# A delta-rule recurrence on one Trainium2 core: state updates on quarters of TensorE's array, read-outs summed by TensorE

## The chip, the cores and the metric

The kernel runs on one core of a Trainium2 chip. The core has a matrix engine (TensorE, PE in the profile; its weight loads are PEld), a vector engine (VectorE, DVE), a scalar engine (ScalarE, ACT), GpSimd (POOL) and SyncE (SP), which here issues most DMAs. Each engine has its own queue of instructions and waits on semaphores. TensorE writes into PSUM, and VectorE and ScalarE read from there. The metric is the device time of one execution in microseconds; the kernel before takes 3509.99 us.

## The reference

One decoder layer on x of 32 sequences x 256 tokens x 256 channels, in float32: a recurrent attention, a cross attention and a mixture of eight experts, each with a residual and a layer norm. The change concerns the recurrent attention. For each sequence and each of 16 heads it keeps a 16 x 16 state S and runs over the 256 tokens:

```python
def step(S, xs):
    r_t, w_t, k_t, v_t, a_t, b_t = xs
    sa = jnp.einsum('bhij,bhj->bhi', S, a_t)
    S = S * jnp.exp(w_t)[:, :, None, :] + sa[..., None] * b_t[:, :, None, :] + v_t[..., None] * k_t[:, :, None, :]
    o_t = jnp.einsum('bhij,bhj->bhi', S, r_t)
    return (S, o_t)
```

## The kernel before, in words

The program has stages with a barrier between: `project` (all products of x with weights; it ends with six coefficients a, b, k, v, w, r for every token, head and channel, stored to `coef_d` in HBM), `scan` (the recurrence), `attend`, `experts` and `finish`. The change touches `scan`, and in `project` only how the coefficients are stored.

In `project` SP stores, for each of 32 sequences, two halves of 128 tokens: in its queue stand the load of x, the bonus stores, the gate stores and then the coefficient stores (`store`, `store_coef`). ACT waits for these stores (`stored`) before it writes the next sequence's key into the same buffer.

In `scan` the 128 partitions are 32 sequences x 4 groups of heads. A partition holds 4 heads of 16 x 16, or 1024 numbers, in two halves h = 0, 1 of 512 (eight rows i of each head), and each half has a PSUM bank, `state[h]`. Decay is folded into the coefficients, so that the state is only added to within a block of TB = 8 steps. Step t, for each half:

- DVE multiplies the state with a (`prod`) and sums over j, which gives u (in `ou`).
- POOL multiplies u with b, which gives `z[h]`; it also makes `x[h]` = v times k for the next step (`outer_kv`).
- PE adds x and then subtracts z into `state[h]`: a 128x128 matmul with the identity `ident`, and one with its negative `nident`, both of 512 columns.
- In the first step of a block (k = 0) DVE also multiplies the state with the block's decay (`kept`), and PE writes that back first.

The output o is the sum over j of the state times r. For even steps DVE gets it with u: one product of 1024 (`two`, with r of the step before and a of this one), and one sum over both. For odd steps DVE only multiplies (`read`, into `r_prod`), and PE sums the 16 values of j by 16 accumulating identity matmuls (`sum_r`, 256 columns for the four odd steps of a block) during the following block, one to two of them per half step by the table `PART`. ACT copies the sums out of PSUM and stores the block's outputs.

PE's queue has, for half 0 and then half 1: wait for DVE to have read the state, [kept], wait for x, x, wait for z, z, one or two summing matmuls. SP loads a block's six coefficients with one DMA when DVE is through with the block before the last, and POOL waits for them at k = 4 (`prepare`). All engines run a loop over pairs of blocks (`steps`), with the first and last pair written out.

Of the kernel before, what the change touches and what calls it, by code (L numbers as in the profile page):

```python
# [31 lines left out]
A_, B_, K_, V_, W_, R_ = range(NC6)  # L32
# [14 lines left out]
def decoder_kernel(nc, d, out):  # L47

    ctx = ExitStack()
    with ctx:  # L50
# [3 lines left out]
        coef_d = dram("coef_d", (B, Q, T, NC6 * G))  # L54
# [19 lines left out]
        project(nc, d, ident, coef_d, bg_d)  # L74
        reuse_semaphores(nc, mark)
        scan(nc, d, ident, nident, coef_d, o_d, w13, s_w13)
# [43 lines left out]
def project(nc, d, ident, coef_d, bg_d):  # L120
    ctx = ExitStack()
    with ctx:
# [109 lines left out]
        with nc.Block() as block:  # L232
# [95 lines left out]
            def _(act):  # L328
# [66 lines left out]
                def rows(b, s, i, more, prev, cur, tail):  # L395
# [6 lines left out]
                    if cur:  # L402
                        act.wait_ge(stored[s], (i + 1) * 32)
                        wait(act, rr_ok, (b - 1) * TT)
                        leave_key(b, s, 0)
# [14 lines left out]
            def _(sp):  # L420
# [31 lines left out]
                def store_coef(b, s):  # L452
                    for t in range(TT):
# [7 lines left out]
                        sp.dma_start(coef_d[bass.ds(b, 1), :, t * P:(t + 1) * P].rearrange("o q t f -> t (o q) f"),  # L461
                                     coef[:, s, t].rearrange("p q n g -> p q (n g)")).then_inc(stored[s], 16)
# [14 lines left out]
                for s in range(2):  # L477
                    for done in (stored[s], g_st[s], bonus_st[s]):
                        sp.wait_ge(done, 32 * (B // 2 + 1))

            @block.vector
            def _(dve):
                dve.memset(wa_b[:], 0.0).then_inc(zeroed, 1)
                dve.memset(x_t[:, :, :, 0:1], 0.0).then_inc(zeroed, 1)
                for s in range(2):
                    dve.sem_inc(stored[s], 32)
# [82 lines left out]
                def rows(b, s, i, more, prev, cur, tail):  # L569
# [8 lines left out]
                    if prev:  # L578
                        dve.wait_ge(stored[1 - s], (i + s) * 32)
# [102 lines left out]
def scan(nc, d, ident, nident, coef_d, o_d, w13, s_w13):  # L682
# [3 lines left out]
    with ctx:  # L686
# [14 lines left out]
        coef = sb("sc_coef", [P, RING * NC6, G])  # L701
# [3 lines left out]
        prod = sb("sc_prod", [P, 2, 2, W])  # L705
        r_prod = sb("sc_r_prod", [P, 2, D, TB // 2, 2, GH])
        U_AT = RING
        ou = sb("sc_ou", [P, RING + 1, HQ, 2, IH])
        state = [ctx.enter_context(nc.psum_tensor(f"sc_state{i}", [P, W], F32)) for i in range(2)]
        o_p = [ctx.enter_context(nc.psum_tensor(f"sc_o_p{i}", [P, 512], F32)) for i in range(2)]  # L710
        ld, stored = both("ld"), both("stored")
        a_ok, prod_ok, u_ok, kept_ok, z_ok, x0_ok, x_ok, s_ok = (both(n) for n in "a prod u kept z x0 x s".split())
        prep_ok, o_m, o_ok = sem("c_prep"), sem("c_o_m"), sem("c_o")
        w13_v = d["L0_ffn_moe_w13"].rearrange("e k n -> (e k) n")
        assert NE * CC == NBK // 2
        coef_v = coef_d.rearrange("b q t f -> (b q) t f")
        o_v = o_d.rearrange("b q t g -> (b q) t g")

        def slot(r, n):

            return (r % RING) * NC6 + n
# [22 lines left out]
        with nc.Block() as block:  # L744
            @block.sync
            def _(sp):
                def load(row, s):
                    sp.dma_start(coef[:, s * TB * NC6:(s + 1) * TB * NC6].rearrange("p (t n) g -> p t (n g)", t=TB),
                                 coef_v[:, bass.ds(row, TB)]).then_inc(ld[s], 16)

# [1178 lines left out]
```

## Time and profile before

| | |
|---|---|
| median of 3 runs | 3509.99 us (3507.96 to 3516.02) |
| the profiled execution | 3511.97 us, span 3510.4 us |
| mean granted TensorE clock | 0.973 |
| PE busy | 3159.6 us, 90% of the span |
| DVE busy | 2479.9 us, 71% |
| POOL busy | 1933.1 us, 55% |
| ACT busy | 969.9 us, 28% |

The shares are means over all stages. By the lines of the instructions, `project` lies at 0 to 478 us, `scan` at 478 to 1736 us, `attend` until about 2660, `experts` until about 3470, and `finish` in the last 41 us. In a row of the timeline, x2 or x16 behind the shapes says how many records in a row are merged into it: an f32 matmul is two records (two passes through the array), so the add of one x is a row with x2. A shape such as 64*128 64x480 is the array's rows and columns in use, and the partitions and columns of the moving operand.

### The profile page before, as it was taken

How to read it: one execution, taken by the hardware profiler on the slowest of the kernel's cores; microseconds unless marked ns; L12 is line 12 of the kernel's file. 1: busy time of each engine (PE TensorE's matmuls, PEld its weight loads, DVE VectorE, ACT ScalarE, POOL GpSimd, SP SyncE). 2: the span in 40 equal slices, each digit the busy share in tenths (PEclk: the TensorE clock that was granted, in tenths of full speed). 3: DMA queues.
4: the chain of work that ended last, by engine and by line, in shares of the span. 5: the costliest groups of instructions: out<-in, count | busy, mean ns of one | idle time of the engine just before them, and what ended most of it. 6: DMA issues, size and time to landing. Idle time of an engine off the chain costs nothing. (4 is left out here: it accounts for less than half of the span.)

```text
span 3510.4 us, 48963 instructions
## 1 busy us (share of the span) xinstructions
PE 3159.6 (90%) x13398; PEld 1894.8 (54%) x13399; DVE 2479.9 (71%) x4326; ACT 969.9 (28%) x2134; POOL 1933.1 (55%) x1967
## 2 busy tenths in 40 slices
PE   7999969999999999999768888888868999999992
PEld 6888834444444444444335555555544666666661
DVE  5888879999999999999657788787862222222226
ACT  5888820000000000000035555555531111111111
POOL 4666578888888888888533445445432222222220
PEclk9999989999999999999879999999988999999996
DMA  4455531112111111121222233233222333333336
GB/s 123 165 185 169 177 127 48 48 48 75 48 48 48 69 48 48 48 75 48 64 75 78 84 111 95 80 102 102 84 86 51 45 46 45 45 45 46 45 45 201
DMA packets 248174, 282.59 MB, mean 81 GB/s; under 512 B 71488, under 2 KB 225600, under 8 KB 244032
## 3 DMA queue, kind: packets, MB, share of 16 engines
q1 hardware_dynamic: 200640, 222.12, 20.1%
q0 software_dynamic: 25728, 34.75, 5.9%
q10 hardware_dynamic: 21760, 25.17, 2.1%
q8 instruction: 21, 0.34, 0.0%
q14 instruction: 25, 0.20, 0.0%
HBM read 153.64 MB, written 128.33 MB: 80 GB/s over the span
## 5 line engine op out<-in xcount | busy, mean ns | idle before, releaser
L790 POOL TENSOR_TENSOR sc_z<-sc_ou,sc_coef 128x512 f32<-128x512 f32 x510 | 538.2, 1055 | 187.6 <-DVE sc_ou L806 187.6
L856 PE MATMUL sc_state<-sc_z,nident 128*128 128x512 f32 x1020 | 544.7, 616 | 40.8 <-POOL sc_z L790 40.1
L769 POOL TENSOR_TENSOR sc_x<-sc_coef 128x512 f32<-128x512 f32 x512 | 540.2, 1055 | 10.1 <-DMA sc_coef<-coef_d 10.1
L856 PE MATMUL sc_state<-sc_x,ident 128*128 128x512 f32 x1024 | 525.3, 595 | 19.0 <-POOL sc_x L769 18.8
L1784 POOL DMA_INDIRECT x_d<-e_y,e_to x136 | 212.0, 1559 | 597.5 <-ACT e_y L1765 575.6
L806 DVE TENSOR_REDUCE sc_ou<-sc_prod 128x64 f32<-128x1024 f32 x510 | 486.7, 954 | 17.5
L1799 DVE COPY e_h_t<-e_ht_p 128x512 f32<-128x512 f32 x136 | 94.1, 692 | 418.4 <-PE e_ht_p L1730 418.4
L856 PEld LDWEIGHTS sc_state<-sc_z,nident 128*128 128x128 f32 x1020 | 174.2, 188 | 359.1 <-POOL sc_z L790 290.8
L907 ACT COPY sc_ou<-sc_o_p 128x128 f32<-128x128 f32 x64 | 13.9, 269 | 1258.9 <-PE sc_o_p L861 1258.9
L839 DVE TENSOR_TENSOR sc_prod<-sc_state,sc_coef 128x1024 f32<-128x1024 f32 x256 | 312.8, 1222 | 48.9 <-DMA o_d<-sc_ou 16.5
L861 PEld LDWEIGHTS sc_o_p<-sc_r_prod,ident 128*128 128x128 f32 x1024 | 194.6, 190 | 212.2 <-issue 208.3
L861 PE MATMUL sc_o_p<-sc_r_prod,ident 128*128 128x256 f32 x1024 | 292.2, 379 | 0.4 <-issue 0.4
L1722 PE MATMUL e_gate_p<-w,e_x_t 128*128 x544 | 257.3, 596 | 1.8 <-DVE e_x_t L1794 1.8
L1737 PE MATMUL e_y_p<-w,e_h_t 128*128 x1088 | 257.5, 380 | 0.9 <-DVE e_h_t L1799 0.9
L1611 POOL TENSOR_TENSOR k_own<-k_t,own 128x480 f32<-128x480 f32 x64 | 62.2, 991 | 352.9 <-DVE k_t L1492 352.9
L1722 PE MATMUL e_up_p<-w,e_x_t 128*128 x544 | 256.0, 593 | 0.0
L856 PEld LDWEIGHTS sc_state<-sc_x,ident 128*128 128x128 f32 x1024 | 194.8, 191 | 94.3 <-issue 47.6
L1446 DVE TENSOR_REDUCE mx<-sc_p 128x8 f32<-128x960 f32 x128 | 148.0, 1156 | 124.8 <-PE sc_p L1148 121.7
L1737 PEld LDWEIGHTS e_y_p<-w,e_h_t 128*128 128x128 f32 x1088 | 196.3, 190 | 22.7 <-issue 1.7
L832 DVE TENSOR_TENSOR sc_prod<-sc_state,sc_coef 128x512 f32<-128x512 f32 x254 | 175.0, 689 | 43.0 <-PE sc_state L856 43.0
L1765 ACT ACTIVATE e_y<-e_y_p,e_to 128x256 f32<-128x256 f32 x136 | 64.4, 473 | 486.4 <-PE e_y_p L1737 479.4
L1806 DVE TENSOR_TENSOR e_h<-e_up_p,e_h 128x512 f32<-128x512 f32 x136 | 94.1, 692 | 142.5 <-PE e_up_p L1722 142.5
(246 smaller groups left out, 5510.5 us busy)
## 6 DMA issues: line engine op xcount, KB each, us to landing
coef_d<-coef SPq DMA_DIRECT2D x64, 768.0 KB, 4.4
sc_coef<-coef_d SPq DMA_DIRECT2D x32, 1536.0 KB, 6.1
e_x<-xs_d SPq DMA_DIRECT2D x136, 128.0 KB, 2.0
bg_in<-bg_d SPq DMA_DIRECT2D x32, 512.0 KB, 4.0
m_send_row<-x_d SPq DMA_DIRECT2D x64, 256.0 KB
x_in<-in_x_dram SPq DMA_DIRECT2D x32, 256.0 KB, 5.2
bg_d<-gate SPq DMA_DIRECT2D x64, 128.0 KB, 1.7
bg_d<-bonus SPq DMA_DIRECT2D x64, 128.0 KB, 3.9
```

The lines of the kernel that those rows point to most:

```text
L769: ins = pool.tensor_tensor(wide(x[:, r % 2, h]), by_i(coef[:, slot(r, V_)].rearrange("p (h f i) -> p h f i", h=HQ, f=2)[:, :, h]), by_j(co ...
L790: pool.tensor_tensor(wide(z[:, h]), by_i(ou[:, U_AT, :, h]), by_j(coef[:, slot(r, B_)]), ALU.mult).then_inc(z_ok[h], 1)
L806: return dve.tensor_reduce(dst, src, AX.X, ALU.add)
L832: dve.tensor_tensor(wide(prod[:, h, 1]), wide(state[h][:]), by_j(coef[:, slot(r, A_)]), ALU.mult).then_inc(a_ok[h], 1)
L839: dve.tensor_tensor(prod[:, h], state[h][:].unsqueeze(1).broadcast_to([P, 2, W]), by_j(two, 2 * HQ), ALU.mult).then_inc(prod_ok[h], 1)
L856: return pe.matmul(state[h][:], weights[:], src, start=start, stop=True, skip_group_check=True)
L861: last = pe.matmul(o_p[s][:, 0:TB // 2 * G], ident[:], r_prod[:, s, j].rearrange("p n f g -> p (n f g)"), start=j == 0, stop=j == D - 1)
L1446: dve.tensor_reduce(m, view, AX.X, ALU.max).then_inc(S["mx"], 1)
L1722: last = pe.matmul(bank[:], x_t[:, s, c], w13[:, bass.ds(e * (CC * 2 * MD) + (c * 2 + half) * MD, MD)], start=c == 0, stop=c == CC - 1)
L1737: last = pe.matmul(y_p[s][:, 0:C], h_t[:, s, m], w2[:, bass.ds(e * MC + m, 1)].rearrange("p o n -> p (o n)"), start=m == 0, stop=m == MC - 1)
L1784: pool.indirect_dma_start(x2_d, bass.IndirectOffsetOnAxis(to[:, m, 0:1], 0), y[:, s], None, compute_op=ALU.add).then_inc(added, 16)
L1799: dve.tensor_copy(h_t[:, s], ht_p[:]).then_inc(ht_ok, 1)
```

## The change

Five things are different in `scan`:

- **Quarters.** An add of x or z is two matmuls, each on a 64x64 quarter of the array (`quarters`). z uses the two quarters on the diagonal (rows 0 to 63 to columns 0 to 63, and 64 to 127 to 64 to 127), x the two others. For that the x of PSUM partitions 0 to 63 has to lie in SBUF partitions 64 to 127 and the other way round; so k and v are kept apart from the other coefficients (`kv_d`, `kv`) and are loaded with the two halves of the partitions exchanged. The kept state is still a 128x128 matmul.
- **Order in PE's queue.** z of half 1 of the step before, x of half 0, sums, z of half 0, x of half 1, sums.
- **Waits.** z waits for the end of the x matmuls of its half (`x_in`), and x at k = 0 for the end of the kept matmul (`kept_in`); a semaphore step (`passed`) stands ahead of each.
- **Read-outs.** Every step's state times r goes to `r_prod` by one DVE product of 512, and PE sums all eight steps of a block: 16 matmuls of 512 columns. ACT copies 128x256 twice a block. Nothing of the output goes through DVE's sum any more.
- **DVE's order** in each half step: product with a, product with r, then the sum.

In `project` each coefficient store becomes two, one to `coef_d` and one to `kv_d`, and in `scan` each load becomes three.

```diff
-A_, B_, K_, V_, W_, R_ = range(NC6)
+A_, B_, W_, R_, K_, V_ = range(NC6)
+NC4 = 4
...
-                        sp.dma_start(coef_d[bass.ds(b, 1), :, t * P:(t + 1) * P].rearrange("o q t f -> t (o q) f"),
-                                     coef[:, s, t].rearrange("p q n g -> p q (n g)")).then_inc(stored[s], 16)
+                        for dst, part in ((coef_d, slice(0, NC4)), (kv_d, slice(NC4, NC6))):
+                            sp.dma_start(dst[bass.ds(b, 1), :, t * P:(t + 1) * P].rearrange("o q t f -> t (o q) f"),
+                                         coef[:, s, t, :, part].rearrange("p q n g -> p q (n g)")).then_inc(stored[s], 16)
...
+                    for half in range(2):
+                        there, here = slice((1 - half) * HP, (2 - half) * HP), slice(half * HP, (half + 1) * HP)
+                        sp.dma_start(kv[here, s * TB * NKV:(s + 1) * TB * NKV].rearrange("p (t n) g -> p t (n g)", t=TB),
+                                     kv_v[there, bass.ds(row, TB)]).then_inc(ld[s], 16)
...
                             for h in range(2):
                                 dve.wait_ge(s_ok[h], t)
-                                if summed:
...
-                                else:
...
+                                dve.tensor_tensor(wide(prod[:, h]), wide(state[h][:]), by_j(coef[:, slot(r, A_)]),
+                                                  ALU.mult).then_inc(a_ok[h], 1)
+                                read((r - 1) % RING, h).then_inc(prod_ok[h], 1)
+                                dve.wait_ge(a_ok[h], t)
+                                dve.tensor_reduce(u[:, :, h], prod[:, h].rearrange("p (h i j) -> p h i j", h=HQ, j=D),
+                                                  AX.X, ALU.add).then_inc(u_ok[h], 1)
...
-                def add(h, src, start=False, weights=ident):
-                    return pe.matmul(state[h][:], weights[:], src, start=start, stop=True, skip_group_check=True)
+                def quarters(h, src, weights, crossed, start=False):
+
+                    for to in range(2):
+                        row = 1 - to if crossed else to
+                        rows = slice(row * HP, (row + 1) * HP)
+                        last = pe.matmul(state[h][to * HP:(to + 1) * HP], weights[rows, row * HP:(row + 1) * HP], src[rows],
+                                         start=start, stop=True, skip_group_check=True)
+                    return last
...
-                        last = pe.matmul(o_p[s][:, 0:TB // 2 * G], ident[:], r_prod[:, s, j].rearrange("p n f g -> p (n f g)"),
+                        last = pe.matmul(o_p[s][:], ident[:], r_prod[:, s, j].rearrange("p n f g -> p (n f g)"),
...
+                def add_z(h, t):
+                    pe.wait_ge(z_ok[h], t)
+                    pe.wait_ge(x_in[h], t)
+                    pe.sem_inc(passed, 1)
+                    quarters(h, z[:, h], nident, False).then_inc(s_ok[h], 1)
+
+                def add_x(h, t, i, s, k):
+                    pe.wait_ge(prod_ok[h], t)
+                    if k == 0:
+                        pe.wait_ge(kept_ok[h], at(pe, i * 2 + s))
+                        pe.matmul(state[h][:], ident[:], kept[:, h], start=True, stop=True, skip_group_check=True).then_inc(kept_in[h], 1)
+                        pe.wait_ge(kept_in[h], at(pe, i * 2 + s))
+                    pe.wait_ge(x_ok[h], t)
+                    pe.sem_inc(passed, 1)
+                    quarters(h, x[:, k % 2, h], ident, True).then_inc(x_in[h], 1)
...
+                            if not (first and r == 1):
+                                add_z(1, at(pe, i * RING + r - 1))
+                            add_x(0, t, i, s, k)
+                            if sums:
+                                sum_r(1 - s, sums[0])
+                            add_z(0, t)
+                            add_x(1, t, i, s, k)
+                            if sums:
+                                sum_r(1 - s, sums[1])
```

PE's queue in the loop of `scan`, the first two steps of a block, before (the second half of k = 0, then k = 1; `sc_o_p` is the summing matmul):

```order
L856 MATMUL sc_state<-sc_kept,ident 128x512
L856 MATMUL sc_state<-sc_x,ident 128x512
L856 MATMUL sc_state<-sc_z,nident 128x512
L882 REGISTER_ALU
L856 MATMUL sc_state<-sc_x,ident 128x512
L856 MATMUL sc_state<-sc_z,nident 128x512
L861 MATMUL sc_o_p<-sc_r_prod,ident 128x256
L856 MATMUL sc_state<-sc_x,ident 128x512
L856 MATMUL sc_state<-sc_z,nident 128x512
L861 MATMUL sc_o_p<-sc_r_prod,ident 128x256
```

and the same place in the changed kernel (x2 is the two quarters of one add):

```order
L888 MATMUL sc_state<-sc_kept,ident 128x512
L863 MATMUL sc_state<-sc_x,ident 64x512 x2
L863 MATMUL sc_state<-sc_z,nident 64x512 x2
L863 MATMUL sc_state<-sc_x,ident 64x512 x2
L870 MATMUL sc_o_p<-sc_r_prod,ident 128x512
L863 MATMUL sc_state<-sc_z,nident 64x512 x2
L863 MATMUL sc_state<-sc_x,ident 64x512 x2
L870 MATMUL sc_o_p<-sc_r_prod,ident 128x512
```

The z of one half moved behind the sums and next to the x of the other half, and a 128x128 matmul of twice the columns now stands between each two pairs of quarters.

DVE's queue in the loop, one step with the single and one with the double product, before:

```order
L832 TENSOR_TENSOR sc_prod<-sc_state,sc_coef 128x512
L806 TENSOR_REDUCE sc_ou<-sc_prod 128x4x8
L811 TENSOR_TENSOR sc_r_prod<-sc_state,sc_coef 128x16x32
L839 TENSOR_TENSOR sc_prod<-sc_state,sc_coef 128x1024
L806 TENSOR_REDUCE sc_ou<-sc_prod 128x2x4x8
L839 TENSOR_TENSOR sc_prod<-sc_state,sc_coef 128x1024
L806 TENSOR_REDUCE sc_ou<-sc_prod 128x2x4x8
```

and in the changed kernel, both halves of every step:

```order
L841 TENSOR_TENSOR sc_prod<-sc_state,sc_coef 128x512
L825 TENSOR_TENSOR sc_r_prod<-sc_state,sc_coef 128x16x32
L845 TENSOR_REDUCE sc_u<-sc_prod 128x4x8
L841 TENSOR_TENSOR sc_prod<-sc_state,sc_coef 128x512
L825 TENSOR_TENSOR sc_r_prod<-sc_state,sc_coef 128x16x32
L845 TENSOR_REDUCE sc_u<-sc_prod 128x4x8
```

The double products and sums are gone, and the read-out moved from behind the sum to ahead of it.

## Rows read from the trace of the kernel before

**Rows 1.** Stretches of project and scan: us, busy us of PE, PEld, DVE, ACT, POOL.
```profile
60.00:478.00 418.00, 396.61 (x1773) 325.76 (x1771) 354.07 (x902) 329.65 (x781) 252.53 (x369) 0.98 0.53 177
478.00:1728.00 1250.00, 1207.22 (x3168) 577.81 (x3169) 1148.14 (x1338) 13.45 (x62) 1058.72 (x1053) 1.00 0.14 52
```

**Rows 2.** Line 856: records, ns min/median/max, first and last start.
```profile
L856 PE MATMUL sc_state<-sc_z,nident x1020: 592/592/697, 484.7 to 1724.9; 128*128 128x512 f32 x170
```

**Rows 3.** Waits from 600 to 1700 us: total us, times, longest.
```profile
PEld sc_state L856 <- POOL sc_z L790: 251.3, 368, 1.4
...
POOL sc_z L790 <- DVE sc_ou L806: 166.1, 226, 2.1
```

**Rows 4.** Timeline of two steps in scan: start us, length us, what, idle before.
```profile
1003.88 1.06 POOL L790 TENSOR_TENSOR sc_z<-sc_ou,sc_coef 128x512 f32<-128x512 f32 x1
...
1004.13 0.69 DVE L832 TENSOR_TENSOR sc_prod<-sc_state,sc_coef 128x512 f32<-128x512 f32 x1 [0.37 <-PE sc_state L856]
...
1004.85 0.69 DVE L806 TENSOR_REDUCE sc_ou<-sc_prod 128x32 f32<-128x512 f32 x1
1004.89 1.06 POOL L769 TENSOR_TENSOR sc_x<-sc_coef 128x512 f32<-128x512 f32 x1
...
1005.21 1.02 PE L856 MATMUL sc_state<-sc_z,nident 128*128 128x512 f32 x2
1005.46 0.68 DVE L811 TENSOR_TENSOR sc_r_prod<-sc_state,sc_coef 128x512 f32<-128x512 f32 x1
...
1006.27 1.23 DVE L839 TENSOR_TENSOR sc_prod<-sc_state,sc_coef 128x1024 f32<-128x1024 f32 x1
1006.29 0.41 PEld L856 LDWEIGHTS sc_state<-sc_x,ident 128*128 128x128 f32 x2
1006.50 1.02 PE L856 MATMUL sc_state<-sc_x,ident 128*128 128x512 f32 x2
...
1007.53 1.22 DVE L806 TENSOR_REDUCE sc_ou<-sc_prod 128x64 f32<-128x1024 f32 x1
...
1008.83 1.05 POOL L790 TENSOR_TENSOR sc_z<-sc_ou,sc_coef 128x512 f32<-128x512 f32 x1 [0.45 <-DVE sc_ou L806]
...
1009.94 1.13 PE L856 MATMUL sc_state<-sc_z,nident 128*128 128x512 f32 x2 [0.27 <-POOL sc_z L790]
...
1011.10 0.69 DVE L832 TENSOR_TENSOR sc_prod<-sc_state,sc_coef 128x512 f32<-128x512 f32 x1
```

**Rows 5.** Timeline of PE in attend, with matmuls of other shapes.
```profile
2010.35 1.89 PE L1166 MATMUL a_p<-x_t,w_q 128*128 128x256 f32 x8
2012.08 1.04 PE L1159 MATMUL pt_p<-ident,pr 128*120 128x128 f32 x8
...
2018.44 1.07 PE L1180 MATMUL num_p<-p_t,v_own 120*32 120x256 f32 x16
2019.33 1.05 PE L1185 MATMUL den_p<-p_t,one 120*32 120x256 f32 x16
2020.30 2.00 PE L1136 MATMUL a_p<-w_o,z_t 128*128 128x256 f32 x8
2022.23 1.07 PE L1148 MATMUL sc_p<-k_own,q_t 64*128 64x480 f32 x4
2023.23 0.95 PE L1136 MATMUL c_p<-router,x_t 128*128 128x8 f32 x7
```

**Rows 6.** Timelines of PE and of SP where scan ends and attend begins.
```profile
1726.31 7.14 PE L861 MATMUL sc_o_p<-sc_r_prod,ident 128*128 128x256 f32 x32 [0.40 <-issue]
...
1738.11 0.43 SPq L1081 DMA_DIRECT2D w_v<-in_L_xattn_Wv_dram  x1
```

**Rows 7.** Waits from 60 to 478 us, of ACT and of SP's queue.
```profile
ACT coef L377 <- DMA coef_d<-coef: 65.9, 30, 2.7
...
SPq L445 <- DVE gate L559: 200.8, 34, 7.2
```

**Rows 8.** DMA issues: count, KB each, median us from issue to landing.
```profile
coef_d<-coef SPq DMA_DIRECT2D x64, 768.0 KB, 4.4
sc_coef<-coef_d SPq DMA_DIRECT2D x32, 1536.0 KB, 6.1
```

More of the change, by code:

```diff
@@ L477, in _ @@
                 for s in range(2):
-                    for done in (stored[s], g_st[s], bonus_st[s]):
+                    sp.wait_ge(stored[s], 64 * (B // 2 + 1))
+                    for done in (g_st[s], bonus_st[s]):
                         sp.wait_ge(done, 32 * (B // 2 + 1))
@@ L700, in scan @@
         RING = 2 * TB
-        coef = sb("sc_coef", [P, RING * NC6, G])
+        HP = P // 2
+        NKV = NC6 - NC4
+        coef = sb("sc_coef", [P, RING * NC4, G])
+        kv = sb("sc_kv", [P, RING * NKV, G])
         x = sb("sc_x", [P, 2, 2, W])
@@ L704, in scan @@
         kept = sb("sc_kept", [P, 2, W])
[L705 to L708, printed above, removed]
+        prod = sb("sc_prod", [P, 2, W])
+        r_prod = sb("sc_r_prod", [P, 2, D, TB, 2, GH])
+        u = sb("sc_u", [P, HQ, 2, IH])
+        o = sb("sc_o", [P, 2, TB, HQ, 2, IH])
         state = [ctx.enter_context(nc.psum_tensor(f"sc_state{i}", [P, W], F32)) for i in range(2)]
-        o_p = [ctx.enter_context(nc.psum_tensor(f"sc_o_p{i}", [P, 512], F32)) for i in range(2)]
+        o_p = [ctx.enter_context(nc.psum_tensor(f"sc_o_p{i}", [P, TB * G], F32)) for i in range(2)]
         ld, stored = both("ld"), both("stored")
-        a_ok, prod_ok, u_ok, kept_ok, z_ok, x0_ok, x_ok, s_ok = (both(n) for n in "a prod u kept z x0 x s".split())
-        prep_ok, o_m, o_ok = sem("c_prep"), sem("c_o_m"), sem("c_o")
+        a_ok, prod_ok, u_ok, kept_ok, kept_in, z_ok, x0_ok, x_ok, x_in, s_ok = (
+            both(n) for n in "a prod u kept kept_in z x0 x x_in s".split())
+        prep_ok, o_m, o_ok, passed = sem("c_prep"), sem("c_o_m"), sem("c_o"), sem("c_passed")
         w13_v = d["L0_ffn_moe_w13"].rearrange("e k n -> (e k) n")
@@ L716, in scan, with kv_slot @@
         coef_v = coef_d.rearrange("b q t f -> (b q) t f")
+        kv_v = kv_d.rearrange("b q t f -> (b q) t f")
         o_v = o_d.rearrange("b q t g -> (b q) t g")
         def slot(r, n):
-            return (r % RING) * NC6 + n
+            return (r % RING) * NC4 + n
+        def kv_slot(r, n):
+            return (r % RING) * NKV + n - NC4
         def wide(ap):
@@ L820, in steps @@
                             t = at(dve, i * RING + r)
-                            before = (r - 1) % RING
-                            summed = before % 2 == 1
                             if k == 0:
@@ L825, in steps @@
                             if k == 1 and not first:
-                                dve.wait_ge(stored[s], 16 * i)
-                            if k == 2 and not first:
                                 dve.wait_ge(o_m, at(dve, i * 2 + s - 1))
@@ L875, in steps @@
                                     pe.wait_ge(x0_ok[h], 1)
-                                    add(h, x[:, 0, h], True).then_inc(s_ok[h], 1)
+                                    quarters(h, x[:, 0, h], ident, True, True).then_inc(s_ok[h], 1)
                                 continue
@@ L880, in steps @@
                                 pe.wait_ge(o_ok, at(pe, i * 2 + s))
-                            for h in range(2):
-                                pe.wait_ge(prod_ok[h], t)
-                                if k == 0:
-                                    pe.wait_ge(kept_ok[h], at(pe, i * 2 + s))
-                                    add(h, kept[:, h], True)
-                                pe.wait_ge(x_ok[h], t)
-                                add(h, x[:, r % 2, h])
-                                pe.wait_ge(z_ok[h], t)
-                                add(h, z[:, h], weights=nident).then_inc(s_ok[h], 1)
-                                if PART[k] and not (first and s == 0):
-                                    sum_r(1 - s, PART[k][h])
+                            sums = PART[k] if not (first and s == 0) else []
+                            if not (first and r == 1):
[7 more added lines that the diff above has]
+                                sum_r(1 - s, sums[1])
                 pairs(pe, steps)
+                add_z(1, T - 1)
                 for h in range(2):
```

53 lines of the change are left out of this document (20 added, 33 removed).

## The prediction

> **What bounds the kernel now.** I read the table by stretches first, to see where the recurrence lies and which engines are full in it: from 478 to 1728 us, at the full TensorE clock, PE is busy for 1207 of 1250 us, DVE for 1148, POOL for 1059 [rows 1]. Three engines are nearly full, so none of them alone is "the" bound. The list of state matmuls gives the rate: the z adds run from 484.7 to 1724.9 us, 1020 records, two to a matmul (an f32 matmul is two passes), two matmuls to a step, so 254 steps lie between the first and the last: 1240.2 / 254 = 4.88 us a step, 39.1 us for a block of eight [rows 2]. The waits say that two things are passed round: PE waits for POOL's z (251 us), POOL for DVE's sums (166 us) [rows 3]. The timeline shows the ring for one half of the state [rows 4]: DVE multiplies the state (1006.27), sums it (1007.53, 1.22 us), POOL makes z (1008.83, 1.05 us), PE adds it (1009.94, 1.13 us), and DVE begins again at 1011.10: 4.83 us in a step with the double product of 1024. In a step with the single product POOL is full: z and x start 1.01 us apart (1003.88, 1004.89). PE streams 0.43 us per pass of 512 columns (two passes merged last 1.02 [rows 4], one 0.59 [rows 2]), so 0.85 a matmul.
>
> **Unit costs.** From rows 4: z matmul to result 1.02 us, plus 0.04 until DVE starts (1005.21 + 1.02 against 1006.27). DVE's sum and the read-out that needs nothing of it start 0.61 apart (1004.85, 1005.46); I take 0.60, and 0.68 to 0.69 for an instruction's whole length. PE starts 0.06 after its releaser ended, and a matmul that has waited for its weights lasts 0.11 more (1.13 against 1.02); with 64 columns of weights instead of 128 I take half, 0.05.
>
> **DVE and POOL.** Today a half is either product, sum and read-out of 512 (0.72 + 0.61 + 0.60) or product and sum of 1024 (1.26 + 1.22), by turns [rows 4]; after, it is always product, read-out, sum: 3 x 0.60 = 1.80, a step 3.6. DVE is relieved; the sum, though, stands behind the read-out, so a half's chain from state to POOL is 0.60 + 0.60 + 0.69 = 1.89, as against 0.72 + 0.69 and 1.26 + 1.22. POOL's work is unchanged: 4 x 1.01 = 4.05 us a step, and one scaling of coefficients a block.
>
> **TensorE.** A pair of 64x64 tiles takes the place of each 128x128 add. The trace has no such quarters; the nearest rows are the attention's. Two row tiles of 64 with 480 columns, two passes each, last 1.07 us together, where four in a row would be 3 x 0.40 + 0.56 = 1.76; sixteen matmuls of 256 columns in four column tiles last 1.07 too, where in a row they would be 16 x 0.21 = 3.4 [rows 5]. So tiles do run beside each other, at full rate, and I take 0.85 us for an add of two quarters: no gain alone, but z of one half and x of the other lie on opposite quarters and can stream together. Against that stand two costs. First, the read-outs: all eight steps of a block go through 16 matmuls of 512 columns, 0.85 each, where they had 256 columns and 0.43: 13.7 us a block instead of 6.9. Second, each summing matmul is 128x128 and stands between quarters, and going from one shape to the other costs. Start to start, 8 matmuls of 256 columns take 1.73 us where the shape stays (2010.35 to 2012.08) and 1.93 where it changed before and after (2020.30 to 2022.23): +0.20. The two row tiles take 1.00 from start to start (2022.23 to 2023.23) instead of 2 x 0.40: +0.20. The column tiles take 1.86 (2018.44 to 2020.30) instead of 1.73: +0.13 [rows 5]. A change there and back thus costs 0.33 to 0.40; 64 columns of weights lie between 32 and 128, and I take 0.35, once in each half step.
>
> **The new ring.** In the changed order PE does z(1), x(0), sum, z(0), x(1), sum. x(0) may not start until DVE has read the state for the read-out. With z(0) starting at 0: state at 1.02, product at 1.06, read-out from 1.66 to 2.34, x(0) streams from 2.45. Then 0.85 for x, 0.85 for the sum, 0.35 for the two changes: z(0) again at 4.50. z(1) starts at 2.25 and covers x(0) all but 0.2 us. The other way round, product, read-out, sum, POOL, is ready at 1.06 + 1.89 + 0.08 + 1.05 + 0.06 = 4.14, and POOL's own 4.05: both hidden under 4.50, and they return if PE becomes shorter than that. PE is the bound, through x and not through z.
> Twice in a block two sums stand in front of z(0): 2 x 0.85 = 1.7. The first step of a block has no sums but keeps a scaled state: DVE ends the fourth operation at 1.06 + 1.80 + 0.68 = 3.54; the 128x128 add of it (1.13 + 0.06) ends at 4.73; the new wait for its end, x (1.02 and 0.11 more), the new wait for x, and z starts at 5.95; behind it in PE's queue the other half does the same (change 0.2, kept 1.02, x 1.1, its wait 0.1), so the next step's x(0) starts at 9.25 and its z(0) at 11.3, 2.3 over two steps of 4.50. Block: 8 x 4.50 + 1.7 + 2.3 = 40.0 us, 5.00 a step against 4.88: 254 x 0.12 = +30 us. The first block has no sums and is about 3 us quicker. After the last step the final 16 sums, bare at 7.14 us now [rows 6], take about 13.8: +7.
>
> **Projection.** Each of the 64 coefficient stores becomes two (512 and 256 KB) on SP. A DMA takes SP 0.43 us to issue [rows 6]; the store lands 4.4 us after issue [rows 8], and ACT waits for it 30 times, 65.9 us in all [rows 7]. The landing comes up to 0.45 us later, so between 0 and 30 x 0.45 = 14 us; PE is busy for 397 of these 418 us [rows 1], so most of ACT's waiting is slack, and I take +2. The three loads of a block instead of one (6.1 us [rows 8]) are asked for four steps (20 us) before POOL scales with them: hidden. Behind the new issues in SP's queue stand the gate stores, 0.9 us later at most, and SP waits 200.8 us for gates now [rows 7]: hidden. ACT copies 128x256 twice instead of 128x128 twice, once a block: it is busy for 13 of 1250 us [rows 1].
>
> **Sum.** The profiled execution took 3511.97 us (span 3510.4), 0.06% over the median of 3509.99. 30 - 3 + 7 + 2 = +36: 3548 by that execution, 3546 by the median, 1% slower.
>
> **Rivals.** In each, a block is eight steps, 1.7 for the two double sums, and what the first step adds, which I take at 2.0 or 1.5 where steps are longer or have more slack.
> 1. *Changing shape is cheap and the kernel is faster.* If full-size sums follow quarters without a loss, PE's way is 4.15 and the ring closes through POOL at 4.14, say 4.2: block 33.6 + 1.7 + 2.0 = 37.3, 4.66 a step, -0.22 x 254 + 6 = -50: 3460. It decides where a change there and back costs less than 0.23 us (then 8 x 4.38 + 4.0 = 39.1, as now). For it: 32-column tiles lose only 0.13 of their 1.86. Against: the full-size run beside them loses 0.20 too. Chance 0.25.
> 2. *x starts only between z's passes.* All tiles of rows 5 start together; one that joins 0.2 us late is not shown. If x waits for z's first pass: half step 0.43 + 0.85 + 0.85 + 0.35 = 2.48, step 4.96, block 39.7 + 1.7 + 2.0 = 43.4, 5.42 a step: +137 + 6: 3653. Chance 0.12.
> 3. *x waits for all of z.* Half step 3 x 0.85 + 0.35 = 2.90, block 46.4 + 1.7 + 1.5 = 49.6, 6.2 a step: +335 + 6: 3850. It would be so if a matmul with a wait of its own can't join those in flight; rows 5 have none with a wait; for the same reason nothing there speaks for it. Chance 0.13. The Trainium skill, TensorE: Matmul & The Clock Gate (Part 3: Packing small matmuls — row/col tiling), points this way: weights load beside running matmuls only where the row group differs, and x's quarters share their rows with z's. By it the time would be that of this rival. The trace has it otherwise for full-size matmuls: x's second weights (1006.29, two loads, 0.41) are loaded while its first pass runs from 1006.50 [rows 4]; for quarters no row shows it.
> 4. *The two quarters of one add run one after the other*, because both write one bank of PSUM from different rows of the array; in rows 5 the row tiles write to different banks and the column tiles share their rows, so no row excludes it. An add then takes 1.71, the other half's beside it: half step 0.2 + 1.71 + 0.85 + 0.35 = 3.1, block 49.8 + 1.7 + 1.5 = 53, 6.6 a step: about +440: 3950. Chance 0.05.
> The rule behind the fourth is the Trainium skill's, TensorEngine Tiling (Gotcha 1: PSUM Pressure): different row tiles cannot access the same PSUM bank simultaneously. Here the two quarters write different partitions of it, and no row shows that case.
>
> **How the numbers follow.** The forecast has 0.45, with its own range of 3515 to 3600 (a change of 0.33 to 0.40 there and back is -5 to +13 us, the unseen spacing of DVE's two reads 0.60 to 0.69 is +23, the projection 0 to +14, the block's first step +-15). A measurement of this kernel can tell about 0.2%, 7 us, from no change. Faster 0.25; same 0.08, the lower end of the forecast's range; slower 0.67. The range of 3455 to 3665 takes in the first two rivals and leaves out the last two, 0.18.
>
> **What the new profile would show.** A z to z distance of one half near 4.5 us in steps 2 to 5 of a block, x(0) starting about 0.2 us behind z(1), and PE idle little: as forecast. The same with DVE and POOL waiting for each other and PE with gaps: rival 1. x starting 0.4 or 0.85 us behind z though the read-out had long ended: rivals 2 and 3. Two records of one add 0.4 us or more apart between its quarters: rival 4. The prediction is wrong in a way that I have not priced if quarters stream slower than 0.43 us a pass, or if the semaphore steps ahead of x and z hold the queue.

## The result, and the profile after

| | before | after |
|---|---|---|
| median | 3510.02 us | 3613.29 us (3606.74 to 3615.88, 4 runs) |
| ratio, 95% interval | | 1.0288 (1.027 to 1.0307) |
| the profiled execution | 3511.97 us, span 3510.4 | 3606.74 us, span 3604.9 |

The changed kernel is 2.9% slower. The forecast was 1% slower, 3546 us: right in sign, in its range, and a third of the size.

The stretches of project and scan in the changed kernel, columns as in [rows 1]:

```profile
60.00:478.00 418.00, 404.15 (x1771) 323.83 (x1770) 352.53 (x899) 328.47 (x780) 249.14 (x364) 1.00 0.53 168
478.00:1828.00 1350.00, 1286.89 (x5228) 367.00 (x5229) 995.59 (x1596) 20.04 (x62) 1070.72 (x1058) 0.99 0.16 51
```

DVE has 996 us of work in scan where it had 1148, and the stage is longer all the same. The z adds (answers to [rows 2]) and PE's last sums (to [rows 6]):

```profile
L863 PE MATMUL sc_state<-sc_z,nident x2040: 589/600/640, 500.1 to 1816.3; 64*64 64x512 f32 x186
```
```profile
1817.77 13.97 PE L870 MATMUL sc_o_p<-sc_r_prod,ident 128*128 128x512 f32 x32 [0.84 <-issue]
```

From these rows the 94.5 us between the two spans can be laid out. The first z comes at 500.1 instead of 484.7: +15.4, before the recurrence has begun. From the first z to the last it is 1316.2 us instead of 1240.2: +76.0, or 5.18 us a step instead of 4.88. The bare sums at the end take 13.97 instead of 7.14: +7. What is left over, -4, lies in the other stages; no run here looks into it.

The timeline of two plain steps (start us, length us, what; x2 beside a 64*64 shape are two records of the four of an add):

```profile
1001.29 0.68 DVE L825 TENSOR_TENSOR sc_r_prod<-sc_state,sc_coef 128x512 f32<-128x512 f32 x1
...
1001.73 0.65 PE L863 MATMUL sc_state<-sc_z,nident 64*64 64x512 f32 x2
...
1002.09 0.22 PEld L863 LDWEIGHTS sc_state<-sc_x,ident 64*64 64x64 f32 x4 [0.17 <-issue]
1002.12 0.65 PE L863 MATMUL sc_state<-sc_x,ident 64*64 64x512 f32 x2
1002.21 0.60 PE L863 MATMUL sc_state<-sc_z,nident 64*64 64x512 f32 x2
1002.57 0.62 PE L863 MATMUL sc_state<-sc_x,ident 64*64 64x512 f32 x2
...
1002.85 0.69 DVE L841 TENSOR_TENSOR sc_prod<-sc_state,sc_coef 128x512 f32<-128x512 f32 x1 [0.29 <-PE sc_state L863]
...
1003.12 1.13 PE L870 MATMUL sc_o_p<-sc_r_prod,ident 128*128 128x512 f32 x2
1003.46 0.68 DVE L825 TENSOR_TENSOR sc_r_prod<-sc_state,sc_coef 128x512 f32<-128x512 f32 x1
...
1004.18 0.65 PE L863 MATMUL sc_state<-sc_z,nident 64*64 64x512 f32 x2
...
1004.29 0.65 PE L863 MATMUL sc_state<-sc_x,ident 64*64 64x512 f32 x2
...
1005.29 1.12 PE L870 MATMUL sc_o_p<-sc_r_prod,ident 128*128 128x512 f32 x2
...
1006.35 0.65 PE L863 MATMUL sc_state<-sc_z,nident 64*64 64x512 f32 x2
```

The ring is the one forecast, here for half 1 (half 0 has the same 4.62, from its z at 1004.18 to the next at 1008.80). z(1) at 1001.73 is ready for DVE at 1002.85; the read-out ends at 1003.46 + 0.68 = 1004.14; x(1) follows at 1004.29, the sum at 1005.29, z(1) again at 1006.35: 4.62 us. The two quarters of an add start together (both in the row with x2, 0.65 long), and x joins z in flight, 0.39 us late (x(0) behind z(1), 0.15 us after its read-out ended at 1001.97) and 0.11 us late (x(1) behind z(0)). z follows each sum at once; in neither row does it wait for POOL.

The first step of a block:

```profile
1024.38 0.65 PE L863 MATMUL sc_state<-sc_z,nident 64*64 64x512 f32 x2
1024.39 0.65 PE L863 MATMUL sc_state<-sc_x,ident 64*64 64x512 f32 x2
...
1027.30 0.68 DVE L848 TENSOR_TENSOR sc_kept<-sc_state,sc_coef 128x512 f32<-128x512 f32 x1
...
1028.03 1.12 PE L888 MATMUL sc_state<-sc_kept,ident 128*128 128x512 f32 x2 [0.50 <-DVE sc_kept L848]
...
1029.31 1.07 PE L863 MATMUL sc_state<-sc_x,ident 64*64 64x512 f32 x4 [0.15 <-PE sc_state L888]
...
1030.49 1.07 PE L863 MATMUL sc_state<-sc_z,nident 64*64 64x512 f32 x4
1031.50 1.13 PE L888 MATMUL sc_state<-sc_kept,ident 128*128 128x512 f32 x2
...
1032.77 1.08 PE L863 MATMUL sc_state<-sc_x,ident 64*64 64x512 f32 x4
...
1034.11 0.65 PE L863 MATMUL sc_state<-sc_z,nident 64*64 64x512 f32 x2 [0.26 <-PE sc_state L863]
1034.35 0.65 PE L863 MATMUL sc_state<-sc_x,ident 64*64 64x512 f32 x2
...
1036.41 0.65 PE L863 MATMUL sc_state<-sc_z,nident 64*64 64x512 f32 x2
```

Half 0 needs 1030.49 - 1024.38 = 6.11 us here and 5.92 in the next step, 12.03 for two. Where kept, x and z follow one another with a wait for the end of the one before, DVE's and POOL's results have long been there, and PE streams one thing at a time.

In projection, the waits of ACT and of PE behind it (total us, times, longest; answers to [rows 7]):

```profile
ACT coef L379 <- DMA kv_d<-coef: 80.0, 29, 4.3
...
PEld wa_p L287 <- ACT th L347: 10.9, 27, 1.0
PEld kg_p L293 <- ACT coef L379: 7.5, 27, 1.3
```

ACT now waits for the second store, kv_d, and PE waits for ACT, 18 us in these two rows together; in the kernel before, the first of these waits was 0.2 us and the second doesn't appear. ACT's key copy behind that wait comes every 13.84 us (308.95, 322.79) where it came every 13.43 (301.20, 314.63). Thirty sequences by 0.41 are 12 us of the 15.4. The stretch of one sequence, before and after (columns as in [rows 1]):

```profile
301.20:314.63 13.43, 13.43 (x62) 11.08 (x61) 11.91 (x32) 10.94 (x27) 8.22 (x12) 1.00 0.53 176
308.95:322.79 13.84, 13.66 (x62) 10.93 (x61) 11.85 (x31) 10.94 (x26) 8.19 (x12) 1.00 0.53 170
```

Before, PE was busy for all of the 13.43 us; the 21 idle us of [rows 1] lay outside this steady part.

### The profile page after: what moved, and what is told of

Same layout as the page of the kernel before. It is cut to its first block and busy times, and to the rows that moved or that the text cites. A ratio compares the mean times of both kernels' runs of the same rounds, so it can differ in the third digit from the quotient of the medians.

```text
span 3604.9 us, 54137 instructions
## 1 busy us (share of the span) xinstructions
PE 3242.3 (90%) x15442; PEld 1677.0 (47%) x15443; DVE 2324.0 (64%) x4582; ACT 975.5 (27%) x2134; POOL 1941.5 (54%) x1967
## 5 line engine op out<-in xcount | busy, mean ns | idle before, releaser
L807 POOL TENSOR_TENSOR sc_z<-sc_u,sc_coef 128x512 f32<-128x512 f32 x510 | 538.1, 1055 | 254.2 <-DVE sc_u L845 246.1
L863 PE MATMUL sc_state<-sc_x,ident 64*64 64x512 f32 x2048 | 554.8, 611 | 30.4 <-POOL sc_x L786 21.1
L841 DVE TENSOR_TENSOR sc_prod<-sc_state,sc_coef 128x512 f32<-128x512 f32 x510 | 352.1, 690 | 340.6 <-PE sc_state L863 339.9
L863 PE MATMUL sc_state<-sc_z,nident 64*64 64x512 f32 x2040 | 548.6, 613 | 20.1 <-POOL sc_z L807 8.7
L870 PE MATMUL sc_o_p<-sc_r_prod,ident 128*128 128x512 f32 x1024 | 555.6, 637 | 0.8 <-issue 0.8
L786 POOL TENSOR_TENSOR sc_x<-sc_kv 128x512 f32<-128x512 f32 x512 | 539.8, 1054 | 12.5 <-DMA sc_kv<-kv_d 12.5
L825 DVE TENSOR_TENSOR sc_r_prod<-sc_state,sc_coef 128x512 f32<-128x512 f32 x512 | 348.3, 680 | 2.0 <-PE sc_state L863 2.0
L845 DVE TENSOR_REDUCE sc_u<-sc_prod 128x32 f32<-128x512 f32 x510 | 344.7, 676 | 0.0
L863 PEld LDWEIGHTS sc_state<-sc_z,nident 64*64 64x64 f32 x2040 | 101.4, 131 | 414.9 <-issue 414.9
L1183 PE MATMUL pt_p<-ident,pr 128*120 128x128 f32 x1024 | 140.1, 280 | 50.4 <-ACT p_t L1298 50.4
```

The lines of the kernel that those rows point to most:

```text
L786: ins = pool.tensor_tensor(wide(x[:, r % 2, h]), by_i(kv[:, kv_slot(r, V_)].rearrange("p (h f i) -> p h f i", h=HQ, f=2)[:, :, h]), by_j(k ...
L807: pool.tensor_tensor(wide(z[:, h]), by_i(u[:, :, h]), by_j(coef[:, slot(r, B_)]), ALU.mult).then_inc(z_ok[h], 1)
L825: return dve.tensor_tensor(r_prod[:, r // TB, :, r % TB, h].rearrange("p j (h i) -> p j h i", h=HQ), state[h][:].rearrange("p (h i j) -> p ...
L841: dve.tensor_tensor(wide(prod[:, h]), wide(state[h][:]), by_j(coef[:, slot(r, A_)]), ALU.mult).then_inc(a_ok[h], 1)
L845: dve.tensor_reduce(u[:, :, h], prod[:, h].rearrange("p (h i j) -> p h i j", h=HQ, j=D), AX.X, ALU.add).then_inc(u_ok[h], 1)
L863: last = pe.matmul(state[h][to * HP:(to + 1) * HP], weights[rows, row * HP:(row + 1) * HP], src[rows], start=start, stop=True, skip_group_ ...
```

## The experiments

Theory A, the prediction's: quarters stream beside each other, PE sets the pace, and it does so through x (which waits for DVE's read-out) and the 128x128 sums between the quarters. The rivals were that the quarters bring nothing, that waiting and issuing cost and not the change of shape, and that z is the gate. Each version starts from the changed kernel, and the last ones put several edits together. What each gave, with the distance of the z adds by the same row as above:

| version | ratio to before (95%) | us a step |
|---|---|---|
| changed kernel | 1.0288 (1.027 to 1.0307) | 5.18 |
| full_adds | 1.0587 (1.0569 to 1.0605) | 5.58 |
| sum_first | 1.0689 (1.0671 to 1.0706) | 5.73 |
| sum_quarters | 0.9994 (0.9984 to 1.0003) | 4.77 |
| no_sums | 0.9939 (0.9921 to 0.9957) | 4.75 |
| one_store | 1.0246 (1.0229 to 1.0263) | 5.18 |
| all_quarters | 0.9974 (0.9965 to 0.9983) | 4.75 |
| all_quarters_order | 1.0057 (1.0042 to 1.0072) | 4.86 |
| order_one_store | 1.0008 (0.9999 to 1.0017) | 4.86 |
| quarters_one_store | 0.9938 (0.9924 to 0.9951) | 4.75 |
| kept_early | 0.9870 (0.9855 to 0.9886) | 4.68 |

**Full adds.**

```diff
-                    for to in range(2):
-                        row = 1 - to if crossed else to
...
+                    return pe.matmul(state[h][:], weights[:], src, start=start, stop=True, skip_group_check=True)
```

> The changed kernel with its adds of x and z undone to one 128x128 matmul each (k and v loaded straight); order, waits and the 512-column sums stay. Theory A (z and x really stream beside each other, and the pair of shape changes costs 0.38 us a half step): without quarters PE streams z, x and sum one after the other, 3 x 0.85 = 2.56 us a half step, 5.12 a plain step against 4.62; block about 43.9 us against 41.5; total about 3690 us (3670 to 3710). Rival B (the quarters bring nothing, shape changes eat the whole overlap): plain step 4.6 or less and total 3613 us or less.

It took 3716.29 us, 6 above the expected range, with the plain step near the expected 5.12. Its timeline:

```profile
1000.71 1.02 PE L860 MATMUL sc_state<-sc_z,nident 128*128 128x512 f32 x2
...
1001.57 1.02 PE L860 MATMUL sc_state<-sc_x,ident 128*128 128x512 f32 x2
...
1002.43 1.02 PE L865 MATMUL sc_o_p<-sc_r_prod,ident 128*128 128x512 f32 x2
...
1003.28 1.02 PE L860 MATMUL sc_state<-sc_z,nident 128*128 128x512 f32 x2
...
1005.86 1.02 PE L860 MATMUL sc_state<-sc_z,nident 128*128 128x512 f32 x2
```

z, x and sum are 0.86 apart, and the same half (here half 1) comes back after 5.15 us (1000.71, 1005.86). The quarters alone are worth 0.53 us a plain step and 3% of the whole: theory A holds, and the rivals by which x or the second quarter would have waited fall. The kernel is slower in spite of its quarters, not because of them; what it lost has to lie in something else that was changed with them, which the next versions take apart.

**DVE's sum ahead of the read-out.**

```diff
-                                read((r - 1) % RING, h).then_inc(prod_ok[h], 1)
                                 dve.wait_ge(a_ok[h], t)
                                 dve.tensor_reduce(u[:, :, h], prod[:, h].rearrange("p (h i j) -> p h i j", h=HQ, j=D),
                                                   AX.X, ALU.add).then_inc(u_ok[h], 1)
+                                read((r - 1) % RING, h).then_inc(prod_ok[h], 1)
```

> The changed kernel with DVE's order put back: product, sum, then the read-out that x waits for. Theory A (x is the gate: the ring is z, product, read-out, x, sum, z): the read-out ends 0.7 us later, so a plain step takes about 5.3 us against 4.62 and the total is about 3790 us (3740 to 3830). Rival B (z through POOL is the gate): z comes 0.6 us earlier, plain step 4.1 to 4.3, total about 3510 us.

3750.89 us. The same half is read at 1001.12 and again at 1006.46 by DVE's first product, 5.34 us a plain step:

```profile
1001.12 0.69 DVE L841 TENSOR_TENSOR sc_prod<-sc_state,sc_coef 128x512 f32<-128x512 f32 x1 [1.61 <-PE sc_state L863]
...
1006.46 0.69 DVE L841 TENSOR_TENSOR sc_prod<-sc_state,sc_coef 128x512 f32<-128x512 f32 x1 [1.01 <-PE sc_state L863]
```

So x is the gate: z's path became shorter, x's longer, and the kernel slower by 4%. The total is 39 us below my figure because I added 0.7 to every step. By the z adds of half 0 (medians over the blocks), the steps with two sums did grow by as much, 5.48 to 6.20, but the kept state hid it: the block's first step grew only from 6.11 to 6.24, and the next stayed at 5.98. That is 1.27 us a block, 39 in all.

**Sums on quarters.**

```diff
-                        last = pe.matmul(o_p[s][:], ident[:], r_prod[:, s, j].rearrange("p n f g -> p (n f g)"),
-                                         start=j == 0, stop=j == D - 1)
+                        for to in range(2):
+                            rows = slice(to * HP, (to + 1) * HP)
+                            last = pe.matmul(o_p[s][rows], ident[rows, rows], r_prod[rows, s, j].rearrange("p n f g -> p (n f g)"),
+                                             start=j == 0, stop=j == D - 1)
```

> The changed kernel with each summing matmul (128x128) made of two 64x64 quarters, on the same diagonal as z, so that no shape change is left but the kept matmul's. Theory A (PE bounds the changed kernel by x, sum and two shape changes in a row): the sum streams beside x and no change is paid, PE falls to 1.7 us a half step, the ring closes through DVE's sum and POOL, plain step 4.2 to 4.3 us against 4.62, block about 38, total about 3495 us (3470 to 3530). Rival B (the shape change isn't what costs, but issuing and waiting is): step within 0.1 of 4.62, total 3590 to 3630 us.

3507.70 us, 2.9% less than the changed kernel, with the same columns to stream:

```profile
1000.60 0.65 PE L863 MATMUL sc_state<-sc_z,nident 64*64 64x512 f32 x2 [0.62 <-POOL sc_z L807]
1000.84 0.65 PE L863 MATMUL sc_state<-sc_x,ident 64*64 64x512 f32 x2
...
1001.29 0.62 PE L863 MATMUL sc_state<-sc_x,ident 64*64 64x512 f32 x2
...
1001.48 1.05 PE L872 MATMUL sc_o_p<-sc_r_prod,ident 64*64 64x512 f32 x4
...
1004.88 0.65 PE L863 MATMUL sc_state<-sc_z,nident 64*64 64x512 f32 x2 [0.32 <-POOL sc_z L807]
```

The sum starts at 1001.48, where z's quarters come free, while x's second pass (from 1001.29) still streams. z(1) is back after 4.28 us (1000.60, 1004.88), and now it waits for POOL, in both rows: the ring has moved to DVE's sum and POOL, where rival 1 of the prediction had put it (4.14, say 4.2). So it isn't the doubled columns of the sums that cost, as long as they can stream beside x; it is their 128x128 shape, with the changes and the standing alone that it brings.

**No sums.** Of a block's 16 summing matmuls 15 are left out, so the read-outs aren't summed.

```diff
                     for j in js:
+                        if j != D - 1:
+                            continue
```

> The changed kernel with 15 of a block's 16 summing matmuls left out (so the read-out values are not summed); x, z, kept, waits and order stay. Theory A (without sums the ring closes through DVE and POOL, not through x): plain step 4.2 to 4.3 us, as in the version with sums on quarters, block about 37, total about 3455 us (3430 to 3480). Rival B (waits and semaphore steps of PE's queue hold the adds whatever stands between them): plain step 4.5 us or more, total above 3530 us.

3488.69 us, above the expected range. Theory A holds for the plain step, and it says more: without the sums a step takes 4.75 us on the mean, with sums on quarters 4.77. In the steps the sums are all but free once they are on quarters; of the 21 us between the spans of the two profiled executions, 15 lie behind the last z, where the bare sums had stood. Plain steps are 4.28 in both (z of one half at 1001.91 and 1006.19):

```profile
1001.91 0.65 PE L863 MATMUL sc_state<-sc_z,nident 64*64 64x512 f32 x2 [0.65 <-POOL sc_z L807]
...
1006.19 0.65 PE L863 MATMUL sc_state<-sc_z,nident 64*64 64x512 f32 x2 [0.65 <-POOL sc_z L807]
```

My total of 3455 was too low, since the block's first step has no sums and keeps its length.

**One store.**

```diff
-                        for dst, part in ((coef_d, slice(0, NC4)), (kv_d, slice(NC4, NC6))):
-                            sp.dma_start(dst[bass.ds(b, 1), :, t * P:(t + 1) * P].rearrange("o q t f -> t (o q) f"),
-                                         coef[:, s, t, :, part].rearrange("p q n g -> p q (n g)")).then_inc(stored[s], 16)
+                        sp.dma_start(coef_d[bass.ds(b, 1), :, t * P:(t + 1) * P].rearrange("o q t f -> t (o q) f"),
+                                     coef[:, s, t].rearrange("p q n g -> p q (n g)")).then_inc(stored[s], 16)
...
+        coef_v = all_v[:, :, 0:NC4 * G]
+        kv_v = all_v[:, :, NC4 * G:]
```

> The changed kernel with one coefficient store of 768 KB per half sequence again (one DRAM tensor with all six; scan loads its two parts out of it in pieces of 1024 and 512 bytes). Theory A (the second store's issue and landing is what makes projection 0.42 us longer a sequence): projection returns to 13.43 us a sequence, total about 3600 us (3597 to 3603), and the loads in smaller pieces stay hidden. Rival B (projection is slower for another reason, or the loads now come late): 3613 us or more.

3594.11 us, just below the expected range: 19 us less by the medians, and by the ratios, each to the kernel before in its own rounds, (1.0288 - 1.0246) x 3510 = 15 us less.

```profile
ACT coef L379 <- DMA coef_d<-coef: 65.2, 29, 2.7
```
```profile
L863 PE MATMUL sc_state<-sc_z,nident x2040: 589/600/641, 485.8 to 1801.8; 64*64 64x512 f32 x186
```

ACT waits 65 us again, the first z is back at 485.8, and the steps are unchanged at 5.18: 14.3 of the 15.4 us that the projection lost were the second store's, and the loads in smaller pieces stay hidden.

**Kept on quarters too, and the sums ahead of x.**

```diff
-                        pe.matmul(state[h][:], ident[:], kept[:, h], start=True, stop=True, skip_group_check=True).then_inc(kept_in[h], 1)
+                        pe.sem_inc(passed, 1)
+                        quarters(h, kept[:, h], ident, False, True).then_inc(kept_in[h], 1)
```

> The changed kernel with the sums and also the kept matmul of a block's first step on the diagonal quarters: no 128x128 matmul is left in the steps of the recurrence. Theory A (the first step's extra over my forecast comes from shape changes round the kept matmul): z to z into k = 1 and k = 2 falls by 0.4 to 0.75 us in sum against the 6.10 + 5.64 of the version with the sums alone on quarters, total about 3490 us (3483 to 3498). Rival B (it comes from the new completion waits and from DVE's fourth operation alone): those steps and the total stay, 3500 to 3510 us.

3500.30 us, 0.2% below sums alone on quarters. Theory A wanted 3483 to 3498 and missed: by the distances of the z adds 5 us were gained, where it had 12 to 23. The shape changes round the kept matmul are a small part of the first step's length. That the rest is the waits and DVE's fourth operation, as rival B has it, this run doesn't show; the last version below moves one of them. The second version moves `sum_r` ahead of `add_x`, in both halves:

> As the version with sums and kept on quarters, and each sum is queued ahead of x, behind z: z(1), sum, x(0), z(0). Theory A (with the sums on quarters the ring closes through DVE and POOL, and PE's order matters only where there are two sums): plain step stays at 4.27, the steps with two sums may fall by up to 0.3 us, total 3475 to 3492 us. Rival B (x issued behind the sum joins late, because the array's issue is in order): plain step above 4.4, total above 3510 us.

3531.05 us, slower by 0.8%, where both theories had missed: A had a gain, B a longer plain step. The total above 3510 is B's, but the plain steps stay at 4.27, and x, though queued behind the sum, starts before it:

```profile
1009.10 0.65 PE L863 MATMUL sc_state<-sc_z,nident 64*64 64x512 f32 x2 [0.27 <-POOL sc_z L807]
1009.45 0.65 PE L863 MATMUL sc_state<-sc_x,ident 64*64 64x512 f32 x2
...
1009.98 1.05 PE L872 MATMUL sc_o_p<-sc_r_prod,ident 64*64 64x512 f32 x4
```

By the z adds of half 0 (medians over the blocks) the two steps with two sums grow, from 4.84 to 5.13 and from 4.46 to 5.00, and so does the step behind the block's first, from 5.16 to 5.49; the one after it falls by 0.28. I followed one of the steps with two sums:

```profile
1021.44 0.68 DVE L825 TENSOR_TENSOR sc_r_prod<-sc_state,sc_coef 128x512 f32<-128x512 f32 x1
1021.92 1.08 PE L863 MATMUL sc_state<-sc_z,nident 64*64 64x512 f32 x4 [0.27 <-POOL sc_z L807]
...
1022.80 0.62 PE L872 MATMUL sc_o_p<-sc_r_prod,ident 64*64 64x512 f32 x2
1022.85 0.65 PE L863 MATMUL sc_state<-sc_x,ident 64*64 64x512 f32 x2
...
1023.66 1.05 PE L872 MATMUL sc_o_p<-sc_r_prod,ident 64*64 64x512 f32 x4
```

x could have started at about 1022.27, 0.15 us behind the end of its read-out (1022.12) and with z in flight, but comes only as the first of the two sums does, at 1022.85. It still starts ahead of the second sum (1023.66). That sums put ahead of x delay it holds for this step, with two sums in a row, and not for the plain ones with one.

> As the version with everything on quarters and sums ahead of x, and one coefficient store as in the kernel before. If the parts add: 16 to 19 us below that version, about 3465 us (3455 to 3475), 1.2% faster than the kernel before. If the pieces of the load or the store now collide with something, 3480 us or more.

3511.77 us. One store brought its gain again, 19 us against the 16 to 19 expected; the total of 3465 had also counted on the order of the sums, which cost instead of gaining.

**Sums and kept on quarters, one store, the order as it was; and kept made ahead of DVE's sum.**

> Sums and kept on the diagonal quarters in the changed kernel's own order (3500 us), with the one coefficient store of the kernel before. If the two gains add (one store was worth 19 us alone): about 3483 us (3477 to 3490), 0.7% faster than the kernel before. If not, 3495 us or more.

3490.53 us, just above the expected range, and 0.9938 of the kernel before: one store brought 13 us here. The next step:

```diff
                                 read((r - 1) % RING, h).then_inc(prod_ok[h], 1)
+                                if k == 0:
+                                    dve.tensor_tensor(wide(kept[:, h]), wide(state[h][:]), by_j(coef[:, slot(r, W_)]),
+                                                      ALU.mult).then_inc(kept_ok[h], 1)
                                 dve.wait_ge(a_ok[h], t)
```

> As that, and in the first step of a block DVE makes the kept state ahead of its sum (product, read-out, kept, sum). Theory A (the first step's extra is the chain DVE's fourth operation, kept matmul, wait, x, wait, z): kept is ready 0.6 us earlier in both halves, z to z into k = 1 falls from 6.14 to about 5.5 us, and the total by 20 to 35 us, to 3450 to 3465 us. Rival B (z through the sum and POOL, now 0.6 later, or PE's queue ends last there): k = 1 at 5.9 us or more, total within 10 us of the version above.

3466.75 us, just above the expected range, 24 us below the version above (20 to 35 were expected) and 1.3% faster than the kernel before. The z adds of the version above and of this one:

```profile
L863 PE MATMUL sc_state<-sc_z,nident x2040: 586/589/641, 486.2 to 1692.4; 64*64 64x512 f32 x186
```
```profile
L863 PE MATMUL sc_state<-sc_z,nident x2040: 586/589/641, 486.1 to 1673.6; 64*64 64x512 f32 x186
```

19 us lie between the first and the last z; the others lie behind it, where nothing was changed. The first step of a block fell from 6.14 to 5.55 us (z of half 0, medians), as theory A had it, so its chain ran through DVE's fourth operation and the kept matmul, and not through the sum and POOL, which now come later. How much each wait on that chain costs, this doesn't separate. This is the fastest version. It keeps what the change was about and takes back the three things that cost: 128x128 matmuls between quarters, a second store, and kept behind the sum.

## Why the prediction was right and wrong

The mechanism and the path held in `scan`, where two terms of the sum were too small: z(0) again at 4.50, and the block's first step at 2.3. In `project` a step of the argument failed, that a busy PE leaves ACT slack, and with it the +2. The two terms weigh so much because the forecast was a small difference of large numbers: 5.00 us a step against 4.88 made +30 us, and the measured 5.18, 3.6% more, made +76.

- **Right: tiles beside each other.** That an add of two quarters streams in 0.85 us, and that x joins z in flight, was taken from lockstep tiles in [rows 5], which didn't show a tile that joins later, so that part was a choice and not a reading; the rows after and the run with full adds show both. With that the prediction's rivals 2, 3 and 4 fall; rival 1 falls with the price of the shape changes below, 0.38 us where it needed less than 0.23. The Trainium skill's rule that weights load beside running matmuls only in other rows of the array (TensorE: Matmul & The Clock Gate, Part 3) would have made x wait: here x's weights load at 1002.09 while z streams, in rows of the array that they share. The Trainium skill's rule that different row tiles can't access one PSUM bank at the same time (TensorEngine Tiling, Gotcha 1) isn't seen either: two row tiles write one bank at once, on different partitions, and start together.
- **Right: the gate.** z, product, read-out, x, sum, z. Moving the read-out by 0.7 us moved the plain step by 0.72.
- **Right: the shape changes.** Forecast 0.35 there and back. Measured: from the end of x's stream (1002.57 + 0.43) to the sum's (1003.12, late by 0.11 for its weights) 0.23, and from the sum's end (1003.23 + 0.85) to z's (1004.18 + 0.05) 0.15: 0.38 us. The run with the sums on quarters took this away along with the wait of one behind the other, so it bounds what both cost, 0.34 us a plain step until POOL takes over; it doesn't separate them. The Trainium skill, TensorEngine Tiling (Key Properties), has it that a change of the tiling mode drains TensorE; the 0.38 us agrees in kind.
- **Wrong in size: "z(0) again at 4.50".** It was 4.62. From z's start to DVE's product it took 1.12 instead of 1.06 (quarters' passes are 0.48 apart the first time, as the weights come late), and from the read-out's end to x 0.15 instead of 0.06; from x to z it was 2.06, a little less than the 2.10 of my sum. 254 x 0.12 = 30 us, the largest part of the miss.
- **Wrong in size: the block's first step, "2.3".** Two steps of half 0 take 12.03, against 2 x 4.62: 2.8. I had priced each completion wait at 0.05 to 0.1; they took 0.16 (kept's end at 1029.15, x at 1029.31), 0.11 and, in half 1, 0.14 and 0.26; and x(0) behind them came 0.24 after z, where I let it start together. 31 x 0.5 = 16 us.
- **Wrong: projection, "+2".** Measured +15.4, just beyond the bound of 14. The step that failed is "PE is busy for 397 of these 418 us, so most of ACT's waiting is slack". A busy PE says that the others' waiting isn't what PE waits for now; it says nothing of how much later they may come before it does. In the steady part PE was even busy without a gap (13.43 of 13.43 us a sequence), and still ACT's copy had no room: with the store landing later, PE waited for ACT, and a sequence took 13.84 us. The prediction's own upper bound, the issue's 0.45 us for each of 30 sequences, was the better figure.
- **Together**: 30 + 16 + 13 = 59 us, beside the 58 that lie between the forecast +36 and the 94.5 of the spans. That they meet so well is partly luck: the -4 of the other stages stands in the 94.5 too, and between the first and the last z the miss is 76 - 27 = 49 us (27 is the +30 less the 3 of the first block), of which 30 + 16 explain 46. The last sums, +7, came as forecast.

## What to carry to other kernels

Give everything that is queued between matmuls on opposite quarters the same tile shape. The quarters were worth 0.53 us a step even with 128x128 sums between them, but each such sum among 64x64 matmuls cost 0.38 us for the two changes and streamed alone, and the same work on quarters cost next to nothing. When an engine waits in every round for a DMA to have stored a buffer before it writes there again, take a longer store as lost time in full, unless you have found the room and not only a busy engine elsewhere. In a ring, put first what the longest path needs, step by step: the order that was right for the plain steps (read-out ahead of the sum) was wrong for kept, which stood behind it.

## What the runs showed of the hardware that I had not expected

TensorE doesn't start matmuls on different quarters strictly in the order of its queue: with the sums ahead of x in the queue, x starts before the one sum of a plain step (1009.45 against 1009.98). It didn't pass two. With two sums queued ahead of it, x starts when the first of them starts, though its own quarters are free (x at 1022.85 beside 1022.80, read-out over at 1022.12); behind one sum in the plain steps, which stayed at 4.27 us, no such delay was seen. PE may look only a little way past a matmul that can't stream yet, but that is a guess: the runs show the order and the delay, not the queue's depth. And where z has itself just waited, x follows at 0.24 us (1034.11 and 1034.35; 1000.60 and 1000.84 with sums on quarters), against 0.01 where both sat ready behind a sum (1024.38, 1024.39): the steps between the two seem to cost time on PE's own sequencer, which I had taken as none.
